# Mask of the row maximum by matmul, separate selectors, and the denominators' transfers issued by ScalarE

## What was changed

Three things. (1) In a fill with a masked part TensorE adds the mask itself: a matmul of the identity with `maskq` accumulates into the last 256 columns of `m_ps`, for both heads, behind both heads' products; VectorE reduces masked and plain columns in one instruction. The tile `mm`, the mask addition and the paired reduction over `mm` are gone. (2) `dmx` is a plain copy of 16x128 instead of a product with a selector to 16x4x128, and `I` uses a selector for each of the four query blocks, eight matmuls of 128 columns instead of two of 512. (3) `D1`, `D4` and `D5` are issued by ScalarE instead of SyncE; `D1` comes at tick 1, `D3` at 5, `D4` at 7 and `D5` at 9, where they came at 0, 7, 7 and 10.

```diff
@@ -518,12 +518,11 @@
         a = self.steps[k][0]
         if k + 1 == self.step0[a + 1]:
             self.add("OC", a)
-            self.add("D1", a)
             if a < NA - 1:
-                for i, later in ((3, 7), (4, 7), (5, 10), (6, 14), (7, 14)):
+                for i, later in ((1, 1), (3, 5), (4, 7), (5, 9), (6, 14), (7, 14)):
                     self.at(later, f"D{i}", a)
             else:
-                for i in range(3, 8):
+                for i in (1, 3, 4, 5, 6, 7):
                     self.add(f"D{i}", a)
                 self.now(("CL", 6))
 
...
@@ -781,22 +776,6 @@
                     i = XUSES[u][1]
                     sp.wait_ge(vW2.sem, 2 * i + 2)
                     _inc(sp.dma_start(d_wf[128 * i:128 * (i + 1), :], xh[:, h_use[u] % 4, :]), sWS, 16)
-                elif kind == "D1":
-                    a = e[1]
-                    sp.wait_ge(aO.sem, a + 1)
-                    if a > 0:
-                        sp.wait_ge(vR.sem, a)
-                    _inc(sp.dma_start(dsb[:], ou[64:65, :]), sD1, 16)
-                elif kind == "D4":
-                    a = e[1]
-                    sp.wait_ge(vR.sem, a + 1)
-                    _inc(sp.dma_start(d_rd[a % 2].rearrange("(p e) -> p e", p=128), drc[:]), sD4, 16)
-                elif kind == "D5":
-                    a = e[1]
-                    sp.wait_ge(sD4.sem, 16 * (a + 1))
-                    if a > 0:
-                        sp.wait_ge(vC.sem, a)
-                    _inc(sp.dma_start(rb[0:64, :], d_rd[a % 2].partition_broadcast(64)), sD5, 16)
                 elif kind == "D7":
                     a = e[1]
                     j, pr = divmod(a, NPAIR)
@@ -1104,6 +1083,13 @@
                 return t.matmul(m_ps[:, h, 0:width], qb[64 * h:64 * h + 64, a % NQ, 128 * s:128 * s + 128],
                                 kring[64 * h:64 * h + 64, x % NK, 0:width], start=True, stop=True)
 
+            def add_masks(f):
+
+                plain = sch.fills[f][3]
+                for h in (1, 0):
+                    _inc(t.matmul(m_ps[:, h, plain:plain + 256], ident[:], maskq[:], start=False, stop=True,
+                                  skip_group_check=True), tM)
+
             t.wait_ge(sIdent.sem, 16)
             t.wait_ge(vInit.sem, 1)
             t.wait_ge(pInit.sem, 2)
@@ -1117,10 +1103,11 @@
                     if a > 0:
                         t.wait_ge(aE.sem, 2 * sch.step0[a])
                     else:
-                        t.wait_ge(sMask.sem, 64)
+                        t.wait_ge(sMask.sem, 48)
                     for h in range(2):
-                        last = t.matmul(s_ps[:, h, :], selh[:, h, :], dmx[:].rearrange("r s q -> r (s q)"),
-                                        start=True, stop=True)
+                        for s in range(4):
+                            last = t.matmul(s_ps[:, h, 128 * s:128 * s + 128], selh[:, s, h, :], dmx[:],
+                                            start=True, stop=True)
                     _inc(last, tI)
                 elif kind == "MT":
                     a = e[1]
@@ -1142,7 +1129,9 @@
                         if f > 0:
                             t.wait_ge(vM.sem, 2 * f - 1)
                         fill_waits(f)
-                        _inc(fill(f, 1), tM)
+                        first = fill(f, 1)
+                        if not sch.fills[f][4]:
+                            _inc(first, tM)
                     if c > 0:
                         t.wait_ge(aE.sem, 2 * k)
                     _inc(score(k, 1), tS)
@@ -1151,7 +1140,11 @@
                             t.wait_ge(vM.sem, 2 * f)
                         if f == sch.fill0[sch.fills[f][0]]:
                             t.wait_ge(vD.sem, sch.fills[f][0])
-                        _inc(fill(f, 0), tM)
+                        second = fill(f, 0)
+                        if sch.fills[f][4]:
+                            add_masks(f)
+                        else:
+                            _inc(second, tM)
                 elif kind == "M":
                     f, alone = e[1:]
                     if not alone:
@@ -1161,8 +1154,15 @@
                     if f > 0 and f == sch.fill0[sch.fills[f][0]]:
                         t.wait_ge(vD.sem, sch.fills[f][0])
                     fill_waits(f)
-                    _inc(fill(f, 1), tM)
-                    _inc(fill(f, 0), tM)
+                    first = fill(f, 1)
+                    second = fill(f, 0)
+                    if sch.fills[f][4]:
+                        if f < sch.fill0[1]:
+                            t.wait_ge(sMask.sem, 48)
+                        add_masks(f)
+                    else:
+                        _inc(first, tM)
+                        _inc(second, tM)
                 elif kind == "PV":
                     k = e[1]
                     a, c = sch.steps[k]
@@ -1297,7 +1297,7 @@
                     if c >= 8 * (a // NPAIR) and c % 2 == 1:
                         a_.wait_ge(tS.sem, 2 * k + 2)
                         if k < 2:
-                            a_.wait_ge(sMask.sem, 64)
+                            a_.wait_ge(sMask.sem, 48)
                         inst = a_.activation(pt[:, k % NP, :, q0:q0 + 128], s_ps[:, :, q0:q0 + 128], AF.Exp,
                                              bias=oflag[:])
                         if q0 + 128 < 512:
@@ -1318,6 +1318,22 @@
                         a_.wait_ge(vC.sem, a)
                         a_.wait_ge(sD1.sem, 16 * a)
                     _inc(a_.activation(ou[0:65, :].rearrange("p (h q) -> p h q", h=2), o_ps[0:65, :, :], AF.Copy), aO)
+                elif kind == "D1":
+                    a = e[1]
+                    a_.wait_ge(aO.sem, a + 1)
+                    if a > 0:
+                        a_.wait_ge(vR.sem, a)
+                    _inc(a_.dma_start(dsb[:], ou[64:65, :]), sD1, 16)
+                elif kind == "D4":
+                    a = e[1]
+                    a_.wait_ge(vR.sem, a + 1)
+                    _inc(a_.dma_start(d_rd[a % 2].rearrange("(p e) -> p e", p=128), drc[:]), sD4, 16)
+                elif kind == "D5":
+                    a = e[1]
+                    a_.wait_ge(sD4.sem, 16 * (a + 1))
+                    if a > 0:
+                        a_.wait_ge(vC.sem, a)
+                    _inc(a_.dma_start(rb[0:64, :], d_rd[a % 2].partition_broadcast(64)), sD5, 16)
                 elif kind == "N6":
                     t = e[1]
                     s = t % 4
@@ -1456,19 +1472,10 @@
                 elif kind == "M":
                     f = e[1]
                     a, s, p, plain, masked = sch.fills[f]
-                    if f == 0:
-                        v.wait_ge(sMask.sem, 64)
+                    width = plain + (256 if masked else 0)
                     for i, h in enumerate((1, 0)):
                         v.wait_ge(tM.sem, 2 * f + 1 + i)
-                        if plain:
-                            inst = v.tensor_reduce(mpart[:, 4 * h + s, p:p + 1], m_ps[:, h, 0:plain], AX.X, ALU.max)
-                        if masked:
-                            settle()
-                            inst = v.tensor_tensor(mm[:, h, :], m_ps[:, h, plain:plain + 256], maskq[:], ALU.add)
-                        _inc(inst, vM)
-                    if masked:
-                        v.wait_ge(vM.sem, 2 * f + 2)
-                        chain(v.tensor_reduce(mpart[:, s:8:4, 8:9], mm[:], AX.X, ALU.max))
+                        _inc(v.tensor_reduce(mpart[:, 4 * h + s, p:p + 1], m_ps[:, h, 0:width], AX.X, ALU.max), vM)
                 elif kind == "MF":
                     a = e[1]
                     v.wait_ge(vM.sem, 2 * sch.fill0[a + 1])
@@ -1485,8 +1492,7 @@
                     v.wait_ge(tT.sem, a + 1)
                     if a > 0:
                         v.wait_ge(tI.sem, a)
-                    _inc(v.tensor_tensor(dmx[:], m_ps[:, 0, :].bitcast(BF16)[0:16, 0:128].unsqueeze(1).to_broadcast([16, 4, 128]),
-                                         sel[:].unsqueeze(2).to_broadcast([16, 4, 128]), ALU.mult), vD)
+                    _inc(v.tensor_copy(dmx[:], m_ps[:, 0, :].bitcast(BF16)[0:16, 0:128]), vD)
                 elif kind == "D3":
                     a = e[1]
                     v.wait_ge(sD1.sem, 16 * (a + 1))
@@ -1555,6 +1561,14 @@
     return out
 
 
+def _select():
+
+    m = np.zeros((16, 4, 2, 128), np.float32)
+    for r in range(16):
+        m[r, r % 4, (r % 8) // 4, :] = 1.0
+    return m.reshape(16, 1024).astype(BFNP)
+
+
 _NC_CACHE = {}
 
 
@@ -1580,8 +1594,7 @@
         lgam=np.ascontiguousarray(f32(L0_ffn_ln_gamma).reshape(16, 128).T),
         lbet=np.ascontiguousarray(f32(L0_ffn_ln_beta).reshape(16, 128).T),
         ident=np.eye(128, dtype=BFNP),
-        sel=np.tile(np.eye(4, dtype=np.float32), (4, 1)),
-        selh=np.repeat(np.tile(np.repeat(np.eye(2), 4, axis=0), (2, 1)), 128, axis=1).astype(BFNP),
+        selh=_select(),
     )
     if "nc" not in _NC_CACHE:
```

(14 more changed lines are left out.)

## The computation

```python
# x: (4, 4096, 2048); 24 heads of 64
xn = layernorm(x)
Q, K, V = xn @ W_Q, xn @ W_K (+ low-rank terms), xn @ W_V (+ low-rank terms)
scores = einsum('bhqd,bhkd->bhqk', Q, K) / sqrt(64)
scores = where(causal, scores, -1e30)
attn = softmax(scores, axis=-1)
x = x + (attn @ V) @ W_O
w_q = clip(round(weight / (mean(abs(weight)) + 1e-5)), -1, 1)
x = x + layernorm(layernorm(x)) @ w_q.T + bias
```

## The kernel as it stood

| | before |
|---|---|
| measured times | 2745.18, 2782.87, 2840.64 us |
| profiled execution, its own time | 2746.28 us |
| span of the profiled core | 2744.7 us (cores 2697.2 to 2744.7) |
| granted clock of the cores | 0.914 to 0.926 |
| TensorE busy | 2263.8 us, 82% |
| VectorE busy | 1705.0 us, 62% |
| ScalarE busy | 1315.7 us, 48% |
| TensorE busy from 2100 to 2560 us | 429.44 of 460 us |
| multiplication that makes dmx | 48, 0.677 us each |
| VectorE before the product with rb, waiting for that transfer | 85.1 us, 20 times |
| dsb, d_rd, rb: issue to landing, median | 2.6, 3.8, 4.0 us |

### One profiled run, no edit

The page is one execution under the profiler, slowest core; times in us unless marked ns, Lnnn a source line. Parts: engine busy times, 40 slices in busy tenths (PEclk is TensorE's granted clock), DMA queues, the critical chain, the costliest instruction groups (busy, mean ns, idle before and its releaser), DMA issues.

```text
span 2744.7 us, 49993 instructions; the slowest of 8 cores (2697.2 to 2744.7 us)
## 1 busy us (share of the span) xinstructions
PE 2263.8 (82%) x11645; PEld 955.4 (35%) x11826; DVE 1705.0 (62%) x3170; ACT 1315.7 (48%) x2433; POOL 668.9 (24%) x1184
## 2 busy tenths in 40 slices
PE   2596887877798798789888888868898999999998
PEld 1254343333244233333332333312333333333343
DVE  4314575657675666777668887656676777777120
ACT  1021243424354455356554444535665667676743
POOL 3212242432322232122112211102212121212143
PEclk8898898998899899889998998868999999999999
DMA  9948375663653453244335764673424444443253
GB/s 213 168 63 146 107 171 106 127 145 88 136 122 80 107 102 87 78 116 87 82 76 160 176 157 123 119 246 89 107 91 112 107 116 109 115 110 97 78 152 93
DMA packets 280206, 326.85 MB, mean 119 GB/s; under 512 B 88240, under 2 KB 245120, under 8 KB 273920
## 3 DMA queue, kind: packets, MB, share of 16 engines
q1 hardware_dynamic: 156032, 187.40, 27.7%
q10 hardware_dynamic: 110592, 101.20, 15.6%
q0 software_dynamic: 13312, 35.03, 7.7%
HBM read 265.71 MB, written 75.89 MB: 124 GB/s over the span
## 4 chain that ended last, share of the span: by engine, by line
PE 49%; DMA 18%; DVE 12%; issue 9%; ACT 5%; POOL 5%; SPq 1%; ACTq 1%; DVEq 1%; POOLq 0%; another core or an unknown queue 0%
PE o_ps L1182 11%; PE s_ps L1089 9%; PE pb L1080 6%; PE m_ps L1104 6%; PE pb L1035 4%; DMA rb<-d_rd 4%; DVE mpart L1464 4%; PE pb L999 4%; PE pb L1058 3%; DMA d_rd<-drc 2%; PE pb L1016 2%; DMA d_dk<-dbf 2%; POOL dbf L899 2%; DMA xst<-x_seq 2%; POOL khat L902 2%
## 5 line engine op out<-in xcount | busy, mean ns | idle before, releaser
L1464 DVE TENSOR_REDUCE mpart<-m_ps 128x1 f32<-128x512 f32 (+1 forms) x1536 | 945.5, 652 | 388.8 <-PE m_ps L1104 382.6
L1104 PE MATMUL m_ps<-kring,qb 64*128 64x512 bf16 (+1 forms) x1728 | 561.6, 390 | 196.5 <-DVE mpart L1464 129.7
L1089 PE MATMUL s_ps<-qb,dring 64*128 64x512 bf16 (+3 forms) x1920 | 590.1, 367 | 34.4 <-ACT pt L1311 16.1
L1311 ACT ACTIVATE pt<-s_ps 128x512 bf16<-128x512 f32 (+1 forms) x672 | 396.4, 590 | 437.7 <-PE s_ps L1089 416.2
L1182 PE MATMUL o_ps<-pt,vring 128*65 128x512 bf16 (+3 forms) x1920 | 563.5, 377 | 45.8 <-POOL pt L915 23.1
L1313 ACT ACTIVATE pt<-s_ps 128x512 bf16<-128x512 f32 (+1 forms) x672 | 395.9, 589 | 87.7 <-PE s_ps L1089 85.1
L999 PE MATMUL pb<-xhat,wk_sb 128*128 128x512 bf16 x1005 | 278.6, 399 | 43.9 <-ACT kst L1252 18.5
L1089 PEld LDWEIGHTS s_ps<-qb,dring 64*128 64x128 bf16 x1920 | 138.7, 94 | 417.5 <-issue 396.7
L946 POOL TENSOR_TENSOR x<-part,x 128x512 f32<-128x512 f32 x128 | 162.9, 1274 | 491.1 <-ACT part L1281 481.2
L1035 PE MATMUL pb<-wv_sb,xhat 128*128 128x512 bf16 (+1 forms) x1299 | 274.3, 342 | 4.9 <-issue 1.2
L1080 PE MATMUL pb<-wf_sb,xnt 128*128 128x512 bf16 x978 | 256.8, 386 | 10.3 <-ACT xnt L1288 6.4
(11 more groups left out here) (95 smaller groups left out, 2005.0 us busy)
## 6 DMA issues: line engine op xcount, KB each, us to landing
xst<-x_seq SPq DMA_DIRECT2D x64, 512.0 KB, 7.0
xst<-wft SPq DMA_DIRECT2D x64, 512.0 KB, 5.5
vring<-d_v ACTq DMA_DIRECT2D x240, 130.0 KB, 2.7
kring<-d_k ACTq DMA_DIRECT2D x240, 128.0 KB, 2.9
dring<-d_dk ACTq DMA_DIRECT2D x240, 128.0 KB, 3.0
x<-x_seq SPq DMA_DIRECT2D x16, 1024.0 KB, 6.2
x<-fbias POOLq DMA_DIRECT2D x16, 1024.0 KB, 8.7
out_own<-x SPq DMA_DIRECT2D x15, 1024.0 KB, 4.6
```

The lines of the kernel that those rows point to most:

```text
L1089: return t.matmul(s_ps[:, h, q0:512], dring[64 * h:64 * h + 64, x % ND, 128 * (c % 4):128 * (c % 4) + 128], qb[64 * h:64 * h + 64, a % NQ, ...
L1104: return t.matmul(m_ps[:, h, 0:width], qb[64 * h:64 * h + 64, a % NQ, 128 * s:128 * s + 128], kring[64 * h:64 * h + 64, x % NK, 0:width], ...
L1311: _inc(a_.activation(pt[:, k % NP, 0, q0:512], s_ps[:, 0, q0:512], AF.Exp), aE)
L1464: inst = v.tensor_reduce(mpart[:, 4 * h + s, p:p + 1], m_ps[:, h, 0:plain], AX.X, ALU.max)
```

## On the chip

The kernel now needs 1.3% less time.

The changed kernel took 2708.55 us (median of 4 runs) against 2764.02 us. The ratio is 0.9868, 95% interval [0.9836, 0.9901], about 36 us less. Timed again on another occasion it gave 0.987 [0.9843, 0.9898].

A forecast was written before the change was run, and what follows sets the result against it. TensorE, busiest and in order, was taken to bound the attention, stopping for VectorE. 95 us of waits back plus 15 from earlier denominators, against 45 of matmuls and 20 on ScalarE: net 45 us less, 2725 us, range 2665 to 2790.

The forecast's parts named there:

- The forecast was 45 us: Whole kernel: net 45 us less than a fast run before, about 2725 us.
- 95 us back out of the 171 us: Attention, TensorE's waits on VectorE's reductions and mask additions: 95 of 171 us expected back from VectorE's lighter work.
- 52 us of them: TensorE in the attention: 384 added mask matmuls of 256 columns, 0.14 us each, 52 us in all.
- 14 us for the selectors: TensorE: eight short selector matmuls in place of two long ones may add 14 us.
- 45 us of this on the path: TensorE: 45 us of added matmuls on the path; much of the rest fits where it waited before 2100 us.
- 15 us gained: Attention: 15 us expected back from earlier denominators.
- 20 us lost on ScalarE: ScalarE, in front of exponentials: issuing 144 transfers or waiting for the write to land costs 20 us.
- SyncE's waits for stores: Denominators' gathers stood behind these on SyncE's queue, costing VectorE 64.4 us; on ScalarE's queue they no longer would.
- the 64.4 us of VectorE's stops: VectorE: five stops, 64.4 us, laid to gathers standing behind SyncE's waits for stores.
- The feared slower outcome: About 2800 us if ScalarE's write wait holds exponentials about 1.5 us in each of 48 pairs and TensorE pays all 66 us.

## Afterwards

### Why the prediction was right in direction and size, and wrong in its terms

**What made the kernel faster.** VectorE, freed of the mask's additions and paired reductions, is worth 40 us (without any mask the kernel took 0.9855 of the time before), the mask's matmuls take 20 us of that back (with them 0.9927), and the earlier denominators' transfers give about 12 us more (the whole change 0.987, with these transfers as they were 0.9915; the two intervals touch). With 3 us for the selectors, not resolved, that is the measured 36 us. The mean span of all the cores, a steadier figure than the slowest core's, fell by 53 us, and splits into 41 us of relief, 18 us back, 8 us for the selectors and 21 us for the transfers. With the transfers alone moved it fell by 26 us, so their part is there without the rest. The forecast was 45 us, within a range that held the result; that the sum came near is luck, as the relief came out 55 us below its term and the other terms 45 us better than theirs. Its 2725 us is 45 us below 2770 us, though, and the fastest run of the kernel before on record then took 2745.18 us: from there the sum gives 2700 us, and 2708.55 us were measured.

**The relief of VectorE was sized too high.** The prediction took 95 us back out of the 171 us in which TensorE waited behind VectorE; the relief measured 40 us. The failed step was to read these waits as VectorE's lack of time. With 139 us less work on VectorE (busy 1565.7 us for 1705.0) and no mask at all, TensorE still waited 162 us for it in front of fills, the mean of eight cores, as against 159 us before. With the denominators' transfers alone moved and all of VectorE's work left, the same waits were 110 us, for 158 us on the same four cores before. The long ones come when VectorE itself stands for a transfer with a finished fill next in its list: at 1794 us in the kernel before VectorE stood 16.48 us for the gathered denominators and TensorE 17.24 us for VectorE, under the name of the reduction. In the kernel without masks eleven stops of 4.1 us and more coincide with such transfers and make 81.1 of the slowest core's 158.1 us. Work taken off an engine shortens none of these. Of the relief's 40 us, 25 show in a wait that the prediction didn't name, in front of the transpose that ends each unit's row maximum (31.8 to 7.1 us); where the rest came from isn't shown. The trace of the kernel before is from another occasion than the rest, on which its cores were 28 us faster, so differences of a few us against it mean nothing.

**The matmuls were cheaper on the path.** The prediction had 52 us of them and 14 us for the selectors, and 45 us of this on the path. TensorE's busy time rose by 36 us for the mask's matmuls, and the selector matmuls took no longer than before (32.7 us before, 31.6 us after), so the selectors' 14 us weren't there. On the path the mask's part cost 20 us. TensorE was 82% busy before from 270 to 2100 us, so part of the addition fell into its pauses.

**The denominators: right that they gain, wrong in why and in the balance.** The prediction had 15 us gained and 20 us lost on ScalarE, a loss of 5; it was a gain of about 12 (21 by the mean of the cores). It held SyncE's waits for stores to be what delayed the gather. The gather of 4 KB was in fact issued at 1763.43 us, ahead of that wait. It landed 31.1 us later, behind a store of 390 KB issued 6 us before it on the same queue (36.6 us to landing) while the output weights were loading. From ScalarE's queue, in the same stretch and beside the same loads, it landed after 9.9 us, and the 17 us stop is gone. Of the 64.4 us of VectorE's stops that the prediction counted, 44.6 us lay past 2560 us, behind the last fill, where they cost TensorE no fill; 41.3 us of them are there in the changed kernel too. What the prediction left out is the product with `rb`, the broadcast denominators: VectorE's stops for that transfer fell from 85.1 us to 28.7 us, and those pause the fills.

**ScalarE's price was real.** ScalarE stood 67.1 us, in 13 stops, for the small write to land before it could issue the broadcast (mean of the eight cores 55 us). Against the same kernel with SyncE issuing at the same new ticks, TensorE's waits behind exponentials rose by 29 us on the mean of the eight cores, more than the 20 us forecast for ScalarE, and ate most of the 41 us that came back behind the reductions. With SyncE issuing, the kernel took 0.988 of the time before, and 0.987 with ScalarE. So in the total the issuer is worth about 3 us, which the intervals don't resolve (7 us by the mean of the cores). The feared slower outcome, all of the matmuls paid and 1.5 us held in each of the 48 units, didn't come: the 67.1 us are 1.4 us a unit, but only some of it reached TensorE, and the matmuls cost 20 us on the path.

**The clock rose a little, and what that gave isn't measured.** Over the whole span, on one chip, the cores' mean granted clock, as a share of 2.4 GHz, was 0.915 before, 0.925 with the mask alone on TensorE, 0.926 with the selectors too and 0.933 in the changed kernel. The rows are the stretch from 1730 to 2100 us on the slowest core. The columns are TensorE, its weight loads, VectorE, ScalarE and GpSimd busy, then the clock, DMA share and GB/s; the kernel before, then the changed one:

```profile
1730.00:2100.00 370.00, 301.87 (x1395) 107.93 (x1413) 242.66 (x438) 205.58 (x379) 61.97 (x77) 0.85 0.49 129
```

```profile
1730.00:2100.00 370.00, 321.11 (x1596) 123.59 (x1594) 238.53 (x427) 220.71 (x404) 68.02 (x85) 0.91 0.51 138
```

Over all eight cores this stretch went from 0.87 (0.85 to 0.89) to 0.90 (0.88 to 0.92). That it rose because TensorE's long idle stop at the gather is gone isn't shown: with the transfers alone moved the stop is gone too, and cores 4 to 7 ran at 0.86 to 0.89.

### What to carry to other kernels

A wait that bears an engine's name isn't proof that the engine lacks time: look at what that engine did in front of the instruction that released the waiter, and if it stood for a transfer, move the transfer or what waits for it. Here moving three small transfers took 48 us off the waits behind VectorE, and 139 us less work on VectorE took off none. Take the work in question away altogether in one run and you have the most that this relief can give; here it was 40 us where the waits said 171 us. Set the same cores, or the mean of all, beside each other: two slowest cores differ by more than some of these terms. When an issue is moved to another engine, count the waits that move with it: a transfer that needs an earlier one landed holds up everything behind it in that engine's list. A broadcast issued some ticks later on ScalarE, which might have kept the gain without the stops, wasn't tried.

### What the runs showed of the hardware

Which queue a small transfer is issued on changed its landing by a factor of three at a busy moment, on all eight cores: the slowest of the 48 gathers took 24.3 to 34.0 us on SyncE's queue in the kernel before, and 9.0 to 11.8 us on ScalarE's in the changed one. It is the queue and not the later issue: at the changed kernel's ticks but on SyncE's queue the slowest gather took 21.4 to 35.4 us, and with the transfers alone moved to ScalarE 9.7 to 12.3 us. The transfers issued from 1740 to 1800 us (KB, us to landing), of the kernel before and of the changed one:

```profile
wo_sb<-wo POOLq DMA_DIRECT2D x2, 768.0 KB, 31.9
...
d_v<-vst SPq DMA_DIRECT2D x1, 390.0 KB, 36.6
...
dsb<-ou SPq DMA_DIRECT2D x1, 4.0 KB, 31.1
```

```profile
wo_sb<-wo POOLq DMA_DIRECT2D x2, 768.0 KB, 30.2
...
d_v<-vst SPq DMA_DIRECT2D x1, 390.0 KB, 34.1
...
dsb<-ou ACTq DMA_DIRECT2D x1, 4.0 KB, 9.9
```

The Trainium skill, "DMA: Bandwidth & Descriptors", section "Queues, rings and completion order", says that each of the two issuing engines has a row of rings of its own, that descriptors of a ring are consumed in its order, and that a DMA engine takes its rows in turn; by that, the small gather passes the store from the other queue, and these rows agree. The same page, section "Issuing engines are not separate DMA queues", says that issuing from several engines only saves the sequencer's issue time; here it also saved 21 us of landing for one transfer (31.1 to 9.9 us), and the measurement decides. ScalarE's queue isn't quick for all: the write of the inverted denominators, 4 KB too, took 13.0 us to land there, issued at 1777.29 us among the weight loads, and 5.3 us on SyncE's queue in the kernel before, issued at 1795.12 us, behind them.
